# Storing recurrent states by token instead of by step, ahead of a feed-forward block

## The edit

The states of the four own steps get a buffer of their own, `runs`, in which the four tokens of a column lie side by side: writing or reading one step goes in strides of four elements (16 bytes), and the feed-forward reads 512 elements in order. The relu has no rearrangement on either side. The early low product with its zeros is done for states up to 32 only. The first chunk of the first product is no longer cut by steps and waits for the last state chunk by chunk. The drift test and the repair path (not taken here) follow the new layout.

```diff
-    ZEROS = RING + 1 + RUN
+    ZEROS = RING + 1
     states, _ = put("states", [P, ZEROS + 1, DC, 2, N], a, F32R)
-    a += ZEROS * state_bytes + 4 * N
+    runs, a = put("runs", [P, DC, 2, OWN], a + ZEROS * state_bytes + 4 * N, F32R)
...
-            return s % RING if s < WARM else RING + s - WARM
+            assert s <= WARM
+            return s % RING if s < WARM else RING
+
+        def state_of(s, m, cols):
+
+            if s > WARM:
+                assert cols == slice(CHECKS, N)
+                return runs[:, m, :, s - WARM - 1::RUN]
+            return states[:, state_slot(s), m, :, cols]
...
-                    rounded = nc.scalar.activation(states[:, state_slot(s + 1), m, 0, cols], pre[:, m, cols], ACT.Tanh)
+                    rounded = nc.scalar.activation(state_of(s + 1, m, cols)[:, 0, :], pre[:, m, cols], ACT.Tanh)
...
-                    nc.scalar.activation(hid_tmp[m % 2][:, :].rearrange("p (n t) -> p t n", t=RUN),
-                                         ps[:, m % 4, :].rearrange("p (t n) -> p t n", t=RUN), ACT.Relu,
-                                         bias=b1_T[:, m:m + 1])\
+                    nc.scalar.activation(hid_tmp[m % 2][:, :], ps[:, m % 4, :], ACT.Relu, bias=b1_T[:, m:m + 1])\
...
-                now = states[:, state_slot(s + 1), m, :, cols]
+                now = state_of(s + 1, m, cols)
...
-                if s > 1:
+                lo_comes_first = 1 < s <= WARM
+                if lo_comes_first:
...
-                    lo_was_first = s > 1 and k == 0 and m in LO_FIRST
-                    nc.tensor.matmul(sums[m][:, :, cols], w_h_hi[:, k, m * P:(m + 1) * P], now[:, k, :, cols],
+                    lo_was_first = lo_comes_first and k == 0 and m in LO_FIRST
+                    nc.tensor.matmul(sums[m][:, :, cols], w_h_hi[:, k, m * P:(m + 1) * P], state_of(s, k, cols),
...
-                    last = nc.tensor.matmul(sums[m][:, 0, cols], w_h_lo_sb[:, k, m * P:(m + 1) * P], now[:, k, 0, cols],
+                    last = nc.tensor.matmul(sums[m][:, 0, cols], w_h_lo_sb[:, k, m * P:(m + 1) * P],
+                                            state_of(s, k, cols)[:, 0, :],
...
-                        for steps in (slice(0, RUN - 1), slice(RUN - 1, RUN)) if m + time == 0 else (slice(0, RUN),):
-                            if m + time == 0:
-                                pe.wait_ge(h_done, DC * (STEPS - RUN + steps.stop))
-                            for k in range(DC):
-                                ins = three(ps[:, m % 4, :].rearrange("p (t n) -> p t n", t=RUN)[:, steps, :],
-                                            [p[:, k, m * P:(m + 1) * P] for p in w1_s],
-                                            [runs[:, steps, k, x, CHECKS:N] for x in range(2)], k == 0, k == DC - 1)
+                        for k in range(DC):
+                            if m + time == 0:
+                                pe.wait_ge(h_done, DC * (STEPS - 1) + k + 1)
+                            ins = three(ps[:, m % 4, :], [p[:, k, m * P:(m + 1) * P] for p in w1_s],
+                                        [runs[:, k, x, :] for x in range(2)], k == 0, k == DC - 1)
```

More of the change, by code:

```diff
@@ L1093, in _ @@
                                             ps[:, DC:2 * DC, N + START], ALU.add).then_inc(start_added, 1)
-            warm, ends = states[:, state_slot(WARM), :, :, :], states[:, state_slot(STEPS), :, :, :]
+            warm, ends = states[:, state_slot(WARM), :, :, :], runs[:, :, :, RUN - 1::RUN]
             dve.wait_ge(h_done, DC * STEPS)
@@ L1100, in _ @@
                                     ALU.subtract)
-            nc.vector.tensor_tensor(drift[:, :, :, TESTS:TESTS + COLS - 1], ends[:, :, :, CHECKS:N - 1].bitcast(F32),
+            nc.vector.tensor_tensor(drift[:, :, :, TESTS:TESTS + COLS - 1], ends[:, :, :, 0:COLS - 1].bitcast(F32),
                                     warm[:, :, :, CHECKS + 1:N].bitcast(F32), ALU.subtract).then_inc(test_step, 1)
@@ L1193, in _ @@
                     if q >= 0:
[L1194 to L1202, removed]
+                        hist, now = f_hist[:, :, 1:P + 1], runs[:, :, :, q * P:(q + 1) * P]
+                        nc.vector.tensor_copy(now[:, :, 0, :], hist).then_inc(h_hi, 1)
+                        dve.wait_ge(h_hi, q + 1)
+                        nc.vector.tensor_tensor(now[:, :, 1, :], hist, now[:, :, 0, :].bitcast(F32), ALU.subtract)\
+                            .then_inc(h_split, 1)
+                        dve.wait_ge(h_split, q + 1)
                 ffn_split(1)
@@ L1402, in _ @@
             for s in range(1, STEPS):
-                cols, now, sums, waited = columns(s), states[:, state_slot(s), :, :, :], step_bank[s % 2], 0
+                cols, sums, waited = columns(s), step_bank[s % 2], 0
                 taken = [0] * DC
-                if s > 1:
+                lo_comes_first = 1 < s <= WARM
+                if lo_comes_first:
                     pe.wait_ge(h0_rounded, s)
@@ L1431, in _ @@
                         last.then_inc(sums_done, 1)
-            runs = states[:, state_slot(WARM + 1):state_slot(STEPS) + 1, :, :, :]
             def ffn(time):
@@ L1569, in _ @@
                         last.then_inc(f_sums, 1)
-                pe.wait_ge(h_split, RUN * OB)
+                pe.wait_ge(h_split, OB)
                 ffn(1)
```

## The computation

```python
x = x + attn(cond(x, cond_1024, W), w_qkv, w_out)      # windowed attention, 16 heads

def recurrence(x, h0, Wx, Wh, b):                      # x (2, 2048, 512)
    xp = jnp.einsum('ntd,dh->nth', x, Wx) + b
    def step(prev_h, xp_t):
        next_h = jnp.tanh(xp_t + prev_h @ Wh)
        return (next_h, next_h)
    _, h = jax.lax.scan(step, h0, jnp.swapaxes(xp, 0, 1))
    return jnp.swapaxes(h, 0, 1)

def ffn(h, W1, b1, W2, b2):                            # 512 -> 2048 -> 512
    h = jax.nn.relu(jnp.einsum('bsh,hi->bsi', h, W1) + b1)
    return jnp.einsum('bsi,ih->bsh', h, W2) + b2

x = x + ffn(recurrence(x, ...), ...)
```

## Baseline

| what | value |
| --- | --- |
| median of three runs | 401.57 us (391.06 to 401.72) |
| the profiled execution | 391.26 us, span 389.5 us |
| TensorE busy | 366.6 us, 94% of the span |
| VectorE, ScalarE busy | 247.5 us, 178.0 us |
| recurrence on TensorE | 151.3 to 291.95 us, about 3.8 us per step at its end |
| first chunk of the first feed-forward product, cut in 24 matmuls | 291.95 to 295.46 us |
| stretches from 264 to 378 us | TensorE busy in all of each, granted clock 1.00 |

### Profiler output for the unedited kernel

One profiled execution on the slowest core, in us unless ns is written; L12 is line 12 of the kernel. 1 busy time (PEld: TensorE's weight loads), 2 busy tenths in 40 slices (PEclk: granted clock), 3 DMA queues, 4 the chain that ended last, 5 costly groups with the idle time before them and its releaser, 6 DMA issues.

```text
span 389.5 us, 6989 instructions; the slowest of 8 cores (384.7 to 389.5 us)
## 1 busy us (share of the span) xinstructions
PE 366.6 (94%) x2678; PEld 327.5 (84%) x2678; DVE 247.5 (64%) x734; ACT 178.0 (46%) x552; POOL 45.6 (12%) x56
## 2 busy tenths in 40 slices
PE   1999989999999888999999999999999999999993
PEld 1599868797778667999999999999998888888872
DVE  0675686756888522688888888888889732333222
ACT  1656546244445434466555656565665233132210
POOL 3700082122223500000000000000000500000000
PEclk9999999999999998899999999999999999999997
DMA  7982000000019501920000000000001000000003
GB/s 216 300 178 99 3 1 2 0 2 2 2 32 314 198 2 44 285 103 3 2 0 3 0 2 3 1 2 2 1 2 28 2 1 0 2 0 0 2 2 114
DMA packets 11385, 18.97 MB, mean 49 GB/s; under 512 B 3952, under 2 KB 3952, under 8 KB 10832
## 3 DMA queue, kind: packets, MB, share of 16 engines
q1 hardware_dynamic: 10464, 17.66, 15.4%
q10 hardware_dynamic: 800, 0.53, 0.5%
q0 software_dynamic: 80, 0.26, 0.3%
HBM read 17.40 MB, written 1.05 MB: 47 GB/s over the span
## 4 chain that ended last, share of the span: by engine, by line
PE 83%; DVE 6%; ACT 4%; issue 3%; DMA 2%; ACTq 0%; DVEq 0%
PE ps L1423 25%; PE ps L1217 12%; PE ps L1219 11%; PE ps L1218 11%; PE ps L1428 9%; PE ps L1354 3%; ACT probs L737 2%; DMA x_nat<-xseq 2%; PE ps L1383 2%; PE ps L1410 2%; PE ps L1318 1%; PE ps L1296 1%; PE ps L1292 1%; DVE row_max L954 1%; PE ps L1364 1%
## 5 line engine op out<-in xcount | busy, mean ns | idle before, releaser
L1423 PE MATMUL ps<-states,w_h_hi 128*128 128x276 f32 (+1 forms) x560 | 137.4, 342 | 1.6 <-DVE states L1029 1.6
L1428 PE MATMUL ps<-states,w_h_lo 128*128 128x138 f32 (+1 forms) x526 | 120.3, 229 | 0.0
L1423 PEld LDWEIGHTS ps<-states,w_h_hi 128*128 128x128 f32 x560 | 104.8, 192 | 2.0 <-issue 1.3
L1428 PEld LDWEIGHTS ps<-states,w_h_lo 128*128 128x128 f32 x526 | 102.4, 195 | 0.0
L761 ACT ACTIVATE states<-pre 128x138 fp32r<-128x138 f32 (+1 forms) x140 | 44.7, 319 | 58.3 <-DVE pre L1022 51.1
L1029 DVE TENSOR_TENSOR states<-pre,states 128x138 fp32r<-128x138 f32 (+1 forms) x144 | 42.8, 297 | 10.9 <-ACT pre L764 10.4
L1016 DVE TENSOR_TENSOR pre<-ps,xp 128x138 f32<-128x138 f32 (+1 forms) x140 | 38.7, 297 | 13.8 <-PE ps L1428 13.7
L779 ACT ACTIVATE hid_tmp<-ps,b_T 128x512 f32<-128x512 f32 x16 | 18.8, 1178 | 57.4 <-PE ps L1219 57.4
L764 ACT ACTIVATE pre<-pre 128x138 f32<-128x138 f32 (+1 forms) x140 | 42.2, 302 | 0.0
L1022 DVE TENSOR_TENSOR pre<-pre,ps 128x138 f32<-128x138 f32 (+1 forms) x140 | 40.9, 292 | 1.2
L737 ACT ACTIVATE probs<-ps,neg_max 128x128 f32<-128x128 f32 x68 | 24.0, 365 | 34.7 <-DVE neg_max L955 29.9
(11 more groups left out here) (205 smaller groups left out, 699.4 us busy)
## 6 DMA issues: line engine op xcount, KB each, us to landing
w_raw<-w SPq DMA_DIRECT2D x8, 1024.0 KB, 14.1
stage_probs<-w_cond SPq DMA_DIRECT2D x4, 256.0 KB, 7.5
stage_own<-w_qkv SPq DMA_DIRECT2D x1, 1024.0 KB, 10.5
stage_q<-w_qkv SPq DMA_DIRECT2D x1, 1024.0 KB, 12.8
stage_v<-w_qkv SPq DMA_DIRECT2D x1, 1024.0 KB, 15.2
stage_probs<-w_out SPq DMA_DIRECT2D x8, 128.0 KB, 3.5
stage_own<-w_x SPq DMA_DIRECT2D x1, 1024.0 KB, 8.1
w_h_raw<-w_h SPq DMA_DIRECT2D x1, 1024.0 KB, 7.7
```

The source lines that it names most:

```text
L1423: nc.tensor.matmul(sums[m][:, :, cols], w_h_hi[:, k, m * P:(m + 1) * P], now[:, k, :, cols], start=(taken[m] == 0 and not lo_was_first), s ...
L1428: last = nc.tensor.matmul(sums[m][:, 0, cols], w_h_lo_sb[:, k, m * P:(m + 1) * P], now[:, k, 0, cols], start=False, stop=(taken[m] == DC))
```

## Forecast, written ahead of the run

TensorE, busy without a gap from 150 to 378 us, was taken as the bound. From 391.3 us, 1.5 lost against 2.0 gained, with a possible strided-read cost up to 7.7, gave likeliest 392 us, range 389 to 401.5.

## On the chip

Change in run time: +0.54%.

The changed kernel took 393.68 us in the median of its runs, and its ratio to the kernel before is 1.0054, with an interval of 1.0034 to 1.0074: slower, but well within 2%. This ratio compares undisturbed runs, which for the kernel before lie near 391 us and not at its median of 401.57, and comes to 2.1 us more. The profiled execution took 393.12 us (391.26 before).

The account below looks back on a forecast made before the run.

Parts of the forecast that it names:

- the term for TensorE's own strided read: Last three recurrence steps: reading 18,432 columns at half speed adds up to 7.7 us; four chances in ten, mostly smaller.
- the named terms: Last steps and feed-forward: 1.5 us lost to waits against 2.0 gained, without TensorE's strided read.
- the likeliest case of 392: Whole kernel: 392 us from the profiled 391.3, practically no change; chance of staying within 2% 0.80.
- The remark on the weight loads: Last three steps: part of the strided read's cost hides under the weight loads, so it is mostly smaller than 7.7 us.
- The range of 389 to 401.5 us: Whole kernel: upper end is the half-speed read with the longer chain of the last steps.
- the case told as the less likely: Last three steps: TensorE's strided read costs time, up to 7.7 us; four chances in ten.
- The waits of the last steps: TensorE waits 0.4 us for each of three steps and 0.3 at the feed-forward's start, 1.5 us lost.
- What the feed-forward gave back: First product: 1.3 us over 16 chunks without four separate runs, 0.7 from a whole first chunk; 2.0 gained.
- The relu: Feed-forward on ScalarE: falls from 1178 to about 604 ns, gaining nothing because TensorE waits for no relu.
- The strided tanh: Last steps on ScalarE: writing with 16 bytes between elements costs about 0.14 us for each tanh of 128.
- The rival: Last three steps: strided reads at a third of full speed or worse, 15 us or more, about 406 us; slower by over 2% 0.18.

## Afterwards

### Why the prediction was wrong where it was

**The main cause.** In the last three steps of the recurrence TensorE reads its moving operand with 16 bytes between elements, and a pair of matmuls (256 and 128 columns) then takes 0.35 us instead of 0.23. Over 48 pairs the three steps took 16.93 us instead of 11.40, 5.5 us more. It was shown from both sides: with the reading in order and everything else changed, the kernel took 389.18 us, 0.58% less than the kernel before; with the strided reading alone put into the kernel before, the three steps took 16.96 us instead of 11.40 and the kernel 398.77 us, 1.85% more. With 0.3 us of a late start the loss is 5.8 us. Against it stand 2.8 us that the feed-forward gains, so that the change costs 3.0 us on a core at nearly the full clock and 0.54% (0.34 to 0.74) in the measured ratio.

**The failed step.** It is the term for TensorE's own strided read. The prediction said that no row priced it, bounded it by a read at half speed (up to 7.7 us), and gave it four chances in ten, "mostly smaller, since part hides under the weight loads". It then kept it out of the named terms: 1.5 us lost and 2.0 gained make 390.8 us from 391.3, and the likeliest case of 392 leaves 1.2 us that no term accounts for. The cost was real and came to 5.5 us.

The remark on the weight loads was right in kind. The bound doubled only the streaming of a pair: 384 columns at 0.42 ns are 0.16 us. But in order a pair takes 0.23, and there the loads of weights start 0.11 to 0.12 us apart, two to a pair, so the loads and not the columns seem to set the pace. Strided, a pair takes 0.35, or 0.92 ns per column, a little slower than half speed (2.2 cycles at 2.4 GHz), and high and low product then take 0.24 and 0.12 us, in the ratio of their columns. So of 0.35 - 0.16 = 0.19 us of slower streaming 0.12 showed, and the rest went into time that the pair had already taken. A half-speed read set against the measured 0.23 would have been 0.32 - 0.23 = 0.09 us a pair, 4.3 us in all, and that was a number for the sum.

The range of 389 to 401.5 us held the time, but it was wide: its upper end lies 1.0 us above what its own terms give (391.3 + 7.7 + 1.5 = 400.5). That 393.7 came near 392 is in part luck, because a feed-forward gain larger than forecast met a loss larger than forecast. "Practically no change" was not what came: the time rose by 0.54%, clear of its interval, and by the case told as the less likely.

**The waits of the last steps.** Expected were 0.4 us for each of three steps and 0.3 at the feed-forward, from the later state chunks and the dropped early product. In the changed kernel step 33 began 0.28 us late and the next steps didn't wait, because TensorE itself had become slower than the chain that feeds it; the first feed-forward chunk took 3.03 us where an undisturbed one takes 2.72, so the 0.3 there came. With the reading in order every wait was there: steps of 4.07 us instead of 3.80, and a feed-forward begun 0.36 us late. That there would be waits was right; 0.4 per step was half again as much as the 0.27 measured, and in the changed kernel most of it was hidden by the larger loss.

**What the feed-forward gave back.** Expected were 1.3 us for a moving operand in one run and 0.7 for an undivided first chunk, 2.0 in all, or 1.7 with its 0.3 us of waits. Measured were 15 x 0.12 = 1.8 us on the first product (2.84 to 2.72 us a chunk), 0.5 on the first chunk (3.51 to 3.03, its waits included) and about 0.04 us per chunk on the second product, 2.8 together by the starts of a whole feed-forward. The reason given was not the right one: four runs with gaps between them cost nothing (2.72 us) when each begins on a boundary of 16 bytes, while one start 8 bytes beside a boundary in each of 12 matmuls cost 0.08 us. The new buffer removes the odd starts along with the gaps; that the several odd starts of before cost the whole 0.12 us is not shown. The gain was undersized because the second product's 2.76 was taken for an undisturbed pace, which is 2.72.

**The relu.** It was said to get faster without effect, and that held: 1178 to 690 ns (604 was forecast, from a copy without a bias), and the kernel before with only this change took 391.23 us, a ratio of 1.0004. The strided tanh was forecast at 0.14 us more and took 0.13 (312 to 443 ns). VectorE's subtraction, which also went from 291 to 397 ns, had no price of its own.

**The rival** of reads at a third of full speed or worse, 15 us and more, didn't come.

### What to carry to other kernels

Moving a stride from the consumer's relu to the producer of a chain also moves it to everybody who reads in between; count those readers, and if TensorE is one, price its moving operand at about 0.9 ns per column where fp32r elements aren't neighbours, as it was at 8 to 32 bytes between them. Compare that with the pace at which the matmuls start now, weights included, and not with the bare streaming time. Where another engine has slack, as ScalarE had beside these matmuls, its strided access is the cheap place to change an order; and what TensorE streams should begin on a 16-byte boundary, which was worth 3% in a stretch of matmuls of 512 columns.

### What the runs showed of the hardware that was not expected

The distance between the elements hardly matters: a pair took 0.35, 0.34, 0.35 and 0.33 us at 8, 12, 16 and 32 bytes, against 0.23 in order. The Trainium skill's page "Advanced Engine Details and Errata", section "SBUF Cachelines", states that SBUF has lines of 16 bytes, that a penalty falls due when each access is to another line, and that at least two hits on a line are needed to absorb the latency of the memory. For 16 and 32 bytes the trace agrees (0.35 and 0.33 us). At 8 bytes two elements lie in each line, yet the pair took 0.35 us, so for this read two hits weren't enough.

Four runs of 128 elements, each begun on a 16-byte boundary, stream as fast as 512 in order (2.72 us per 12 matmuls), but a start 8 bytes beside such a boundary costs 3% (2.80 us, in one execution, six chunks on each of its cores). Strided writes by ScalarE and VectorE beside TensorE didn't slow it: its pairs kept 0.23 us with both going on.
